# First residual, row moments and slice weights of a graph network made one stage, ScalarE normalizing

## The edit

`row_moments`, `first_residual`, `SliceLogits` and `slice_weights` become one program part, `slice_stage`, written out slot by slot with no hardware loop. In slot s, ScalarE scales the aggregate of block s, GpSimd adds the biased x to it, VectorE takes the statistics of block s-2, and the moments are finished in chunks of CH = 7 blocks, each with a Sqrt on ScalarE. ScalarE normalizes block s-11 with scale and bias (`ACT.Identity`), and TensorE's slot u belongs to slot s = u+12 of the others (LAG = 12). The weights are loaded from SyncE's queue in its slot 4; VectorE widens a bias in slot 5 and scales the maps in slot 8. SyncE also stores x1.

```diff
--- before.py
+++ after.py
@@ -648,82 +648,6 @@
-def row_moments(nc, core, name, steps, rows, load=None, store=None, side=None, beside=None):
-
...
-def first_residual(nc, core, x, b2, x1_rows, beside):
-
-    inv = core.hot[:, 3, 0:NB].rearrange("p (b h) -> p b h", b=NB)
-    bias = core.hot[:, 2, 0:D]
-    x_ring = core.work[:, 0:DEEP * D].rearrange("p (r n) -> p r n", r=DEEP)
-    weight_sums(nc, core, "s2", 1, inv, b2, bias)
...
-    row_moments(nc, core, "x1", (own_part,), place, load, store, add_bias, beside)
...
-class SliceLogits:
...
-def slice_weights(nc, core, wl, bl):
+def slice_stage(nc, core, x, b2, x1_rows, w_xt, b_x, w_slice, b_slice, temp, wl, bl):
 
 
 
     HC = NH * NSL
-    RINGX = 6
-    xl = core.work[:, 5632:5632 + RINGX * D].rearrange("p (r n) -> p r n", r=RINGX)
+    RX, RS = 7, 8
+    LAG = CH + 5
+    inv_sum = core.hot[:, 3, 0:NB]
+    bias2 = core.hot[:, 2, 0:D]
+    at = [0]
+
+    def scratch(n, parts=P):
+        at[0] += n
+        return core.arena[0:parts, at[0] - n:at[0]]
+
+    wx = scratch(NH * D, DH).rearrange("c (h k) -> c h k", h=NH)
+    ws, bx = scratch(NSL, DH), scratch(NH, DH)
+    bx_wide = scratch(NH * P, DH).rearrange("c (h p) -> c h p", h=NH)
+    bs, inv_t = scratch(NSL), scratch(NH)
+    map_bias = scratch(HC).rearrange("p (h g) -> p h g", h=NH)
+    xl = core.work[:, 5632:5632 + RX * D].rearrange("p (r n) -> p r n", r=RX)
+    x_ring = core.work[:, 5632 + RX * D:5632 + 2 * RX * D].rearrange("p (r n) -> p r n", r=RX)
     xlt = core.work[:, 4 * D:6 * D].rearrange("p (r n) -> p r n", r=2)
     logits = core.work[:, 1536:1536 + 2 * HC].rearrange("p (r n) -> p r n", r=2)
     expd = core.work[:, 2560:2560 + 2 * HC].rearrange("p (r n) -> p r n", r=2)
     sw = core.work[:, 3584:3584 + 2 * HC].rearrange("p (r n) -> p r n", r=2)
     total = core.work[:, 4608:4608 + HC]
     high, weight_sum, inv = (core.work[:, 5120 + 8 * n:5128 + 8 * n] for n in range(3))
+    agg = core.arena[:, AGG0:ARENA].rearrange("p (b n) -> p b n", b=NB)
+    m = core.moments
 
     def by_head(t):
         return t.rearrange("p (h g) -> p h g", h=NH)
@@ -1417,110 +1274,220 @@
     def wide(t):
         return t.unsqueeze(2).to_broadcast([P, NH, NSL])
 
-    SLOTS = NB + 4
+    def place(b):
+        return agg[:, b, 0:D]
+
+    def overwritten(b):
+
+        return ((b + 1) * HC - AGG0 - 1) // ACW if (b + 1) * HC > AGG0 else -1
+
+    SLOTS = NB + LAG + 5
     with ExitStack() as st:
-        (tile_set, tile_turned, tile_copied, product, biased, shifted, exp_set, sw_set, sw_turned, swt_copied,
-         tokens_done, totalled) = sems(nc, st, "tile_set tile_turned tile_copied product biased shifted exp_set sw_set "
-                                               "sw_turned swt_copied tokens_done totalled")
+        (weights_in, bias_in, inv_set, own_set, biased_x, x1_set, counted, moments_set, rooted, norm_set, bias_wide_set,
+         maps_done, maps_set, tile_set, tile_turned, tile_copied, product, biased, shifted, exp_set, sw_set, sw_turned,
+         swt_copied, tokens_done, totalled) = sems(
+            nc, st, "weights_in b2_in inv_set own_set biased_x x1_set x1_counted x1_moments x1_rooted norm_set "
+                    "bias_wide_set maps_done maps_set tile_set tile_turned tile_copied product biased shifted exp_set "
+                    "sw_set sw_turned swt_copied tokens_done totalled")
+        x_in, kept = ring_sems(nc, st, "x_in", RX), ring_sems(nc, st, "x1_kept", RS)
         block = st.enter_context(nc.Block())
...
+        @block.sync
+        def _(sp):
+            sp.dma_start(bias2, b2.rearrange("h d -> (h d)").partition_broadcast(P)).then_inc(bias_in, 16)
+            for s in range(NB + 3):
+                if s < NB:
+                    rows = TAIL if s == NB - 1 else P
+                    ge(sp, x1_set, s - RX + 1)
+                    sp.dma_start(x_ring[0:rows, s % RX], x[s * P:s * P + rows, :]).then_inc(x_in[s % RX], 16)
+                if s == 4:
+                    for t, a in ((wx, w_xt.rearrange("(h c) k -> c h k", h=NH)), (ws, w_slice), (bx, b_x),
+                                 (bs, b_slice.partition_broadcast(P)), (inv_t, temp.partition_broadcast(P))):
+                        sp.dma_start(t, a).then_inc(weights_in, 16)
+                if s >= 3:
+                    b = s - 3
+                    sp.wait_ge(x1_set, b + 1)
+                    ge(sp, kept[b % RS], b // RS * 16)
+                    sp.dma_start(x1_rows[b * P:(b + 1) * P, :], place(b)).then_inc(kept[b % RS], 16)
+            for r in range(RS):
+                sp.wait_ge(kept[r], 16 * ((NB + RS - 1 - r) // RS))
 
         @block.gpsimd
         def _(pool):
             nc.gpsimd.memset(total, 0.0).then_inc(totalled, 1)
+            pool.wait_ge(bias_in, 16)
+            for s in range(NB + LAG + 4):
+                if s < NB:
+                    pool.wait_ge(x_in[s % RX], (s // RX + 1) * 16)
+                    nc.gpsimd.tensor_tensor(x_ring[:, s % RX], x_ring[:, s % RX], bias2, ALU.add).then_inc(biased_x, 1)
+                b = s - LAG - 4
+                if 0 <= b < NB:
+                    rows = TAIL if b == NB - 1 else P
+                    pool.wait_ge(totalled, b + 1)
+                    pool.wait_ge(sw_set, b + 1)
+                    nc.gpsimd.tensor_tensor(total[0:rows], total[0:rows], sw[0:rows, b % 2], ALU.add).then_inc(totalled, 1)
+                if s < NB:
+                    pool.wait_ge(biased_x, s + 1)
+                    pool.wait_ge(own_set, s + 1)
+                    nc.gpsimd.tensor_tensor(place(s), place(s), x_ring[:, s % RX], ALU.add).then_inc(x1_set, 1)
+        @block.vector
+        def _(dve):
+            def chunk(q):
+                return m[:, q * CH:(q + 1) * CH]
+            nc.vector.tensor_scalar(inv_sum, agg[:, :, D], 1.0e-30, None, ALU.max)
+            dve.drain()
+            nc.vector.reciprocal(inv_sum, inv_sum).then_inc(inv_set, 1)
+            for s in range(NB + LAG + 3):
+                mid, old = s - LAG - 2, s - LAG - 3
+                q_new, sums = divmod(s - CH - 2, CH)
+                q_new = q_new if sums == 0 and 0 <= q_new < NB // CH else None
+                q_root, rest = divmod(s - CH - 3, CH)
+                q_root = q_root if rest == 0 and 0 <= q_root < NB // CH else None
+                if 0 <= mid < NB:
+                    dve.wait_ge(product, mid + 1)
+                    nc.vector.tensor_tensor(logits[:, mid % 2], core.bank(2 + mid % 2), bl, ALU.add).then_inc(biased, 1)
+                if 0 <= old < NB:
+                    dve.wait_ge(exp_set, old + 1)
+                    nc.vector.tensor_reduce(weight_sum, by_head(expd[:, old % 2]), AX.X, ALU.add)
+                if 0 <= s - 2 < NB:
+                    dve.wait_ge(x1_set, s - 1)
+                    row_stats(nc, core, s - 2, place(s - 2)).then_inc(counted, 1)
+                if q_new is not None:
+                    mq = chunk(q_new)
+                    nc.vector.tensor_tensor(mq[:, :, 0:1], mq[:, :, 4:5], mq[:, :, 7:8], ALU.add)
+                    nc.vector.tensor_tensor(mq[:, :, 9:10], mq[:, :, 4:5], mq[:, :, 7:8], ALU.subtract)
+                    nc.vector.tensor_tensor(mq[:, :, 1:2], mq[:, :, 5:6], mq[:, :, 8:9], ALU.add)
+                if q_root is not None:
+                    mq = chunk(q_root)
+                    dve.wait_ge(rooted, q_root + 1)
+                    nc.vector.reciprocal(mq[:, :, 2:3], mq[:, :, 1:2])
+                if s == 5:
+                    dve.wait_ge(weights_in, 80)
+                    nc.vector.tensor_copy(bx_wide, bx.unsqueeze(2).to_broadcast([DH, NH, P])).then_inc(bias_wide_set, 1)
+                    nc.vector.tensor_scalar(inv_t, inv_t, 0.1, 5.0, ALU.max, ALU.min)
+                if s == 8:
+                    dve.wait_ge(maps_done, 1)
+                    for k in range(2):
+                        nc.vector.tensor_tensor(by_head(wl[:, k]), by_head(core.bank(2 + k)), wide(inv_t), ALU.mult)
+                    nc.vector.tensor_tensor(map_bias, by_head(core.bank(6)), bs.unsqueeze(1).to_broadcast([P, NH, NSL]), ALU.add)
+                dve.drain()
+                if 0 <= mid < NB:
+                    nc.vector.tensor_reduce(high, by_head(logits[:, mid % 2]), AX.X, ALU.max)
+                if 0 <= old < NB:
+                    nc.vector.reciprocal(inv, weight_sum)
+                if q_new is not None:
+                    mq = chunk(q_new)
+                    nc.vector.tensor_scalar(mq[:, :, 0:1], mq[:, :, 0:1], 0.5, None, ALU.mult)
+                    nc.vector.scalar_tensor_tensor(mq[:, :, 9:10], mq[:, :, 9:10], 0.25, mq[:, :, 9:10], ALU.mult, ALU.mult)
+                    nc.vector.tensor_scalar(mq[:, :, 1:2], mq[:, :, 1:2], 1.0 / D, EPS, ALU.mult, ALU.add)
+                if q_root is not None:
+                    mq = chunk(q_root)
+                    nc.vector.scalar_tensor_tensor(mq[:, :, 9:10], mq[:, :, 0:1], -1.0, mq[:, :, 2:3], ALU.mult, ALU.mult)\
```

(168 more changed lines are left out.)

## The computation

```python
x = x + _L0_gnn_ref(_layernorm(x, axis=-1), src, dst, ...)        # first residual: x1
x = x + _L0_ffn_ref(_layernorm(x, axis=-1)[None], ...)[0]
# in _L0_ffn_ref (H = 8 heads, D = 64, G = 64 slices, DIM = 256, INNER = 512):
x_mid = (x @ W_x + b_x).reshape(B, N, H, D).transpose(0, 2, 1, 3)
temp = jnp.clip(temperature, 0.1, 5.0)
slice_weights = jax.nn.softmax((x_mid @ W_slice + b_slice) / temp, axis=-1)
slice_norm = slice_weights.sum(axis=2)
slice_token = jnp.einsum('bhnc,bhng->bhgc', fx_mid, slice_weights)
```

## Baseline

| | |
|---|---|
| median of 3 runs | 5529.9 us (5522.09 to 5532.14) |
| the profiled execution's own time | 5524.89 us |
| its span | 5523.0 us |
| mean granted TensorE clock | 0.852 |
| busy in the span: PE, VectorE, ScalarE, GpSimd | 3726.0, 3837.7, 2111.3, 3485.3 us |
| instructions | 86,321 |

### One profiled run, no edit

The page is one execution under the profiler, slowest core; times in us unless marked ns, Lnnn a source line. Parts: engine busy times, 40 slices in busy tenths (PEclk is TensorE's granted clock), DMA queues, the critical chain, the costliest instruction groups (busy, mean ns, idle before and its releaser), DMA issues. The chain is left out here.

```text
span 5523.0 us, 86321 instructions
## 1 busy us (share of the span) xinstructions
PE 3726.0 (67%) x19039; PEld 2626.5 (48%) x19039; DVE 3837.7 (69%) x10975; ACT 2111.3 (38%) x6995; POOL 3485.3 (63%) x3697
## 2 busy tenths in 40 slices
PE   5566676766667767776597666666666666666667
PEld 3455555555444444444246444444444444444445
DVE  6699999999688888887786655555553555555556
ACT  0499999998266655664230000000003000000004
POOL 1477777775277777775330777777771777777762
PEclk7799999999799998998798787888887787777779
DMA  3344444443244444444205333333332333333332
GB/s 100 105 127 127 126 123 127 125 126 98 90 132 131 132 132 132 131 131 111 75 6 144 108 106 105 105 105 105 105 105 74 105 105 105 105 105 105 104 89 92
DMA packets 285817, 602.79 MB, mean 109 GB/s; under 512 B 70679, under 2 KB 143701, under 8 KB 285734
## 3 DMA queue, kind: packets, MB, share of 16 engines
q0 software_dynamic: 169600, 466.20, 30.2%
q1 hardware_dynamic: 94682, 115.82, 6.9%
q10 hardware_dynamic: 21452, 19.86, 1.1%
HBM read 555.40 MB, written 46.21 MB: 109 GB/s over the span
## 5 line engine op out<-in xcount | busy, mean ns | idle before, releaser
L979 POOL DMA_INDIRECT work<-rows_gat,idx_ring x1760 | 1665.6, 946 | 826.8 <-issue 511.3
L1862 POOL DMA_INDIRECT work<-rows_gin,gin_idx x1764 | 1671.3, 947 | 794.0 <-issue 673.0
L1980 PE MATMUL psum<-work,hot 128*128 128x257 f32 (+1 forms) x3528 | 1263.2, 522 | 797.5 <-DMA work<-rows_gin,gin_idx 372.5
L1921 DVE SCALAR_TENSOR_TENSOR arena<-arena,step_same,psum 128x257 f32 (+1 forms) x1764 | 849.1, 481 | 948.3 <-PE psum L1980 740.1
L1980 PEld LDWEIGHTS psum<-work,hot 128*128 128x128 f32 x3528 | 889.7, 267 | 1138.9 <-issue 573.5
L1173 PE MATMUL psum<-arena,hot 128*128 128x258 f32 (+1 forms) x3520 | 1065.9, 431 | 244.8 <-DVE arena L1038 186.3
L1038 DVE SCALAR_TENSOR_TENSOR arena<-arena,psum 128x129 f32 (+1 forms) x2640 | 950.5, 388 | 123.5 <-PE psum L1173 54.4
L1222 ACT ACTIVATE arena<-hot,arena 128x128 f32<-128x128 f32 x2640 | 793.6, 387 | 477.4 <-DVE arena L1008 438.6
L1173 PEld LDWEIGHTS psum<-arena,hot 128*128 128x128 f32 x3520 | 647.6, 206 | 529.1 <-DVE arena L1038 305.3
L1245 ACT ACTIVATE arena<-work,arena 128x129 f32<-128x129 f32 (+1 forms) x2640 | 891.9, 425 | 11.1
L1158 PE MATMUL psum<-ident,arena 128*128 128x128 f32 x2640 | 432.7, 309 | 405.4 <-DVE arena L1052 256.2
(11 more groups left out here) (303 smaller groups left out, 3606.3 us busy)
## 6 DMA issues: line engine op xcount, KB each, us to landing
arena<-dl_rows SPq DMA_DIRECT2D x220, 256.0 KB, 3.4
work<-rows_gin,gin_idx POOLq DMA_INDIRECT x1764, 2.8
work<-rows_gat,idx_ring POOLq DMA_INDIRECT x1760
rows_gat<-work SPq DMA_DIRECT2D x49, 130.0 KB, 1.8
rows_gat<-work SPq DMA_DIRECT2D x49, 129.0 KB, 2.2
rows_gin<-arena ACTq DMA_DIRECT2D x49, 128.5 KB, 3.6
x_rows<-arena ACTq DMA_DIRECT2D x49, 128.0 KB, 2.3
work<-x_rows SPq DMA_DIRECT2D x49, 128.0 KB, 3.7
```

Of the source, the lines that this page charges most:

```text
L979: nc.gpsimd.indirect_dma_start(ring[:, c, j], None, table, bass.IndirectOffsetOnAxis(ap=idx_ring[:, c, j:j + 1], axis=0)).then_inc(rows_in ...
L1862: nc.gpsimd.indirect_dma_start(ring[:, c, j], None, table, bass.IndirectOffsetOnAxis(ap=idx_ring[:, c, j:j + 1], axis=0)).then_inc(rows_in ...
L1921: nc.vector.scalar_tensor_tensor(own, own, same[:, j:j + 1], sums(j), ALU.mult, ALU.add)\
L1980: nc.tensor.matmul(sums(j), pick[:, c % 2, j], ring[:, c, j], start=True, stop=True)\
```

## Measured

Faster: a run takes 0.65% less time than it did.

The changed kernel takes 5490.15 us (median of 4 runs, 5489.01 to 5494.09) against 5529.39 us before (4 runs): 39.2 us less, a ratio of 0.9935 with a 95% interval of 0.9919 to 0.995.

The account below looks back on a forecast made before the run. The prediction took TensorE as the bound of the slice work, at 4.12 us a block, once its wait for the residual ended. It summed 5529.9 - 46 (earlier start) + 5 (slot additions) = 5489 us, range 5472 to 5513.

Parts of the forecast that it names:

- The front: Stage start to first slice transpose: the wait for 42 of 49 blocks goes, transpose near 2638, 46 us earlier.
- the map: Ahead of the first transpose: weights land near 2620.5, map matmuls take 10.7 us, scaling, first moments and normalization about 7.
- The pace: Slice slots: TensorE's 4.12 us a block nearly holds; 0.1 us a slot allowed for additions, 5 us over 49 blocks.
- The table loads: ScalarE's changes between Sqrt and Exp: 1.28 us each, twice a chunk, mostly hidden in ScalarE's slack.
- the small moment operations: VectorE's moment work every seventh slot: about 0.2 us a slot, leaving VectorE at 3.9 of 4.12 us.
- the way to slower: Busy GpSimd stretches VectorE by 1.27, slots reach 5.2 us, about 5545 us; chance of slower by over 0.2%: 0.05.

## Afterwards

### Why the prediction was right

**The main cause.** Before, no slice work could start until the residual of all 49 blocks, and then their moments, were done: TensorE's first slice transpose came 79.07 us after the stage's first operation. Now it comes after 29.07 us. The residual of the other blocks runs beside the slice work, with its scaling and adds in time that ScalarE and GpSimd had free. With the moments finished in one chunk of 49 blocks instead of seven of 7, and TensorE's work lagging by as much, the kernel took 5530.33 us, 1.0004 of before (0.9993 to 1.0015). So joining the program parts, writing out the loops and moving the work between the engines give nothing in sum without the early start: together they made the front 2.45 us longer and the slots 2.75 us shorter. A slot here is one block's turn in the order of every engine, 48 of them from VectorE's first addition of a bias to the logits to its last. The changed kernel saves 50 us at the front and gives back 10.5 in the slots; the stage goes from 288.62 to 249.21 us, and the kernel from 5529.39 to 5490.15.

**The front.** The forecast took 46 us off, with the first transpose some 33 us behind the start; it was 29.07, so this term was 4 us too small. The step was right, that the map (weights in, 48 small matmuls, the scaling) stands ahead of the first transpose. With the weights' loads issued four slots earlier the transpose came at 24.72 us. Its sizes were a little off: the weights landed 12.8 us after the start, not 15, and what lies between the map matmuls and the transpose took 5.8 us, not 7.

**The pace.** The forecast was that TensorE's 4.12 us a slot would nearly hold, with 0.1 us a slot allowed for all additions, 5 us in sum. Ordinary slots held, at 4.09 us. The two slots in which a chunk's moments are finished did not, at 4.96 to 5.05 and 5.28 to 5.38 us in most chunks, and the sum was 10.5 us against the slots before. This term was mis-sized by a factor of two. Against the same stage without overlap (193.91 us for 48 slots) the overlapped one needs 13.2 us more (207.13). With Copy in place of Sqrt, so without table loads, 6.5 us of them went away (the kernel took 5476.54 us). Without GpSimd's bias add 5.0 did (5480.37 us), with both 10.5 (5477.08 us in one run), and 2.8 remain.

**The steps that failed in it.** The table loads of 1.28 us, twice a chunk, were called mostly hidden in ScalarE's slack. ScalarE does have the slack, 30 of 50 us busy. But VectorE needs the root early in its next slot, and waited 0.77 us for it. A share of idle time says nothing about when the idle time comes. "The Trainium skill" page "ScalarE: Activation LUTs", section "What ACT_TABLE_LOAD costs", gives about 1283 ns for the load, and this trace agrees with 1.28 us. It adds about 1380 ns of drain at every switch, which this case does not show, as the Sqrt begins at 2717.20, within 0.01 us of its load's end.

GpSimd's hold on VectorE had no term of its own in the sum, only in the way to slower below, and cost 5.0 us, 1 us of it counted in the 6.5 as well. And the small moment operations were spread over seven slots, 0.2 us each, against a slack that VectorE has in every slot (0.22 us of waiting). They come in two slots, and slack left in the others does not help: with both costs away these two still took 4.44 to 4.54 and 4.19 us.

**The way to slower** was that GpSimd, busy most of the slot, would stretch all of VectorE's operations by 1.27, up to 5545 us. The ratio was the mean of one operation of the residual before over its usual length. There half of them took 483 to 486 ns and single ones up to 999, so it was not an even stretch. It happened on a small scale only, where two operations met: the softmax's subtraction rose from 693 to 774 ns on average, one small sum from 0.16 to 0.70 us. VectorE's operations with one operand in PSUM and its reductions kept their times (688 ns with GpSimd's bias add, 690 without, and 686 for a reduction in both). The mean stretch of one operation with two SBUF operands does not carry over to a slot in which most operations are of another kind. "The Trainium skill" page "SBUF — State Buffer", section "Who interferes with whom", says that a VectorE instruction with two SBUF inputs contends with a GpSimd instruction that reads SBUF, while one with at most one SBUF input, outside the modes that use two ports, does not. The rows agree.

**What carried the total.** The two misses, 4 us too little saved and 5.5 us too little paid, have opposite signs. That the forecast of 5489 us lies within 1.2 us of the measured 5490.15 is luck; its terms were off by 4 and more.

**Moving the residual off VectorE** was worth about 4 us, by one trace of each. With it back on VectorE as one fused operation the ordinary slots take 4.30 us instead of 4.09, and the stage is 4.2 us longer (5495.83 us in all).

### What to carry to other kernels

Where a stage waits for a whole pass only because a statistic is finished for all blocks at once, finish it in chunks, and count the gain as the later stage's earlier start. Then look for what still stands ahead of that start, here the loads of small weights. Price the overlap by the slots in which the chunk is finished, not by the engines' average slack: a table load in front of a value that an engine with little slack needs early is paid, and so is a VectorE operation with two SBUF operands that meets a GpSimd one. Operations that come once a chunk are counted in their slot, and not as a mean over all slots.

### What the runs showed that was not expected

- A VectorE operation on seven elements a partition took 0.70 us in every chunk of the stretch (mean of 4), and 0.16 us when GpSimd's bias add was left out: the time was set by GpSimd's operation of 0.74 us, which ended with it, and not by its own length.
- A table load also costs through a third engine. It held up ScalarE's scaling, GpSimd's adds waited 1.47 us and moved over a VectorE operation, which took 1.11 us instead of 0.69. With the loads away both effects went, and the slot fell from 5.37 to 4.21 us.
- The contention goes both ways. With the residual back on VectorE, the fused operation (591 ns on average) met GpSimd's bias add, which took 909 ns on average instead of 729.
- Without hardware loops and with the normalization on ScalarE, and no overlap, 48 slots took 193.91 us against 196.66 before. In the loop every second slot or so had taken 4.15 to 4.26 us. Which of the two differences does it was not tried.
